# Attention stage: k's terms spread by GpSimd's DMA queue, and earlier projections

**Profiler page.** The page is one execution under the profiler, slowest core; times in us unless marked ns, Lnnn a source line. Parts: engine busy times, 40 slices in busy tenths (PEclk is TensorE's granted clock), DMA queues, the critical chain, the costliest instruction groups (busy, mean ns, idle before and its releaser), DMA issues.

```text
span 748.5 us, 16695 instructions
## 1 busy us (share of the span) xinstructions
PE 589.4 (79%) x6220; PEld 388.6 (52%) x6220; DVE 525.9 (70%) x1414; ACT 387.6 (52%) x691; POOL 227.1 (30%) x300
## 2 busy tenths in 40 slices
PE   2789955543589889898899668888776999999675
PEld 1677743543245344453454357677554465565454
DVE  6998857666465765756542477998889576676695
ACT  4598849200566767667578672231475222222474
POOL 7355665101210201202000231677455112111243
PEclk9999995665599999999999878999999999999999
DMA  9401131002112011021110000000000000000012
GB/s 321 92 4 31 32 136 63 0 1 63 28 39 60 25 48 44 25 64 28 39 52 16 1 1 0 1 0 0 1 1 1 0 1 0 1 0 1 1 42 71
DMA packets 36495, 24.95 MB, mean 33 GB/s; under 512 B 19779, under 2 KB 34629, under 8 KB 36037
## 3 DMA queue, kind: packets, MB, share of 16 engines
q1 hardware_dynamic: 35772, 23.37, 10.9%
q10 hardware_dynamic: 648, 0.59, 0.3%
HBM read 10.32 MB, written 2.10 MB: 17 GB/s over the span
## 4 chain that ended last, share of the span: by engine, by line
PE 38%; DVE 24%; ACT 13%; issue 11%; DVEq 7%; SPq 2%; POOL 2%; POOLq 2%; DMA 0%; ACTq 0%
PE ps L861 6%; ACT z L388 5%; PE ps L1103 3%; PE ps L1098 3%; ACT shared L1169 3%; PE ps L780 3%; DVEq L351 2%; DVE shared L1778 2%; PE ps L840 2%; SPq L432 2%; PE ps L1089 2%; PE ps L1090 2%; DVE st L350 2%; PE ps L833 2%; DVE shared L1783 2%
## 5 line engine op out<-in xcount | busy, mean ns | idle before, releaser
L1243 ACT ACTIVATE shared<-ps 128x1024 f32<-128x1024 f32 x144 | 143.2, 1022 | 67.4 <-PE ps L840 67.2
L369 POOL TENSOR_TENSOR rstd<-arg,minus_half 128x4 f32<-128x4 f32 (+1 forms) x56 | 63.5, 1135 | 263.0 <-DVE arg L357 175.6
L388 ACT ACTIVATE z<-x_tile,shift,rstd 128x128 f32<-128x128 f32 (+1 forms) x192 | 78.2, 483 | 42.0 <-POOL shift L373 41.6
L861 PE MATMUL ps<-shared 128*32 128x512 f32 (+7 forms) x1024 | 85.6, 444 | 12.3 <-DVE shared L1596 12.2
L840 PE MATMUL ps<-shared 36*64 36x448 bf16 (+7 forms) x1024 | 57.8, 298 | 0.0
L861 PEld LDWEIGHTS ps<-shared 128*32 128x32 f32 x1024 | 26.3, 113 | 49.8 <-issue 33.6
L350 DVE BATCH_NORM_STATS2 st<-x_tile 128x6 f32<-128x128 f32 (+1 forms) x224 | 48.4, 277 | 0.2
L517 POOL TENSOR_TENSOR shared<-shared 128x512 f32<-128x512 f32 x32 | 35.5, 1109 | 40.6 <-ACT shared L1160 40.6
L407 PE MATMUL ps<-ident,z 128*128 128x128 f32 x128 | 26.9, 348 | 26.5 <-ACT z L388 25.3
L833 PE MATMUL ps<-mask_add,ident_b 64*64 64x128 bf16 x576 | 36.6, 244 | 13.3 <-DVE att_bias L1702 7.3
L833 PEld LDWEIGHTS ps<-mask_add,ident_b 64*64 64x64 bf16 x576 | 16.6, 105 | 54.1 <-issue 25.8
(11 more groups left out here) (193 smaller groups left out, 1398.7 us busy)
## 6 DMA issues: line engine op xcount, KB each, us to landing
shared<-shared SPq DMA_DIRECT2D x180, 48.0 KB
shared<-in_x_blocks SPq DMA_DIRECT2D x4, 512.0 KB, 5.9
x_tile<-in_x SPq DMA_DIRECT2D x1, 2048.0 KB, 10.4
shared<-shared SPq DMA_DIRECT2D x16, 128.0 KB, 3.0
shared<-in_zeros SPq DMA_DIRECT2D x2, 1024.0 KB, 5.5
out_x<-x_tile SPq DMA_DIRECT2D x8, 256.0 KB, 2.3
late<-in_dft_f SPq DMA_DIRECT2D x1, 768.0 KB, 4.3
shared<-shared ACTq DMA_DIRECT2D x12, 48.0 KB
```

The source lines that it names most:

```text
L369: ins = e.tensor_tensor(rstd[q][:, 0:k, :], arg[q][:, 0:k, :], minus_half[:, 0:k * NT].rearrange("p (k i) -> p k i", k=k), ALU.pow)
L388: ins = e.activation(z[q][:, i, :], x_tile[:, tile(seq(stage, b), i)], ACT.Identity, bias=shift[q][:, i:i + 1], scale=rstd[q][:, 0, i:i + 1])
L861: ins = e.matmul(bank(4)[32 * i:32 * i + 32, KB * j:T], v_pair[q][:, j, 4 * g + i, :], pr_, start=(j == 0), stop=(j == 4))
L1243: e.activation(dst, src, ACT.Exp, scale=SCALE).then_inc(s("p_ready"), 1)
```

**Old kernel.**

| what | value |
|---|---|
| median of 3 runs | 750.36 us |
| the profiled execution's own time | 750.59 us |
| its span in the profile | 748.5 us |
| TensorE, VectorE, ScalarE, GpSimd busy | 79%, 70%, 52%, 30% |
| granted TensorE clock, mean | 0.912 |
| exponentials of the attention (L1243) | 144 x 1022 ns |
| weighing of the values (L861) | 1024 x 444 ns, 12.3 us idle before |

**Reference program.**

```python
x_bigram = jnp.concatenate([x, x_prev], axis=-1)
q1 = (x_bigram @ W1_q).reshape(B, T, H, 4)
q2 = (x_bigram @ W2_q).reshape(B, T, H, 4)
L_q = exterior(q1, q2)
k1 = (x @ W1_k).reshape(B, T, H, 4)
k2 = (x @ W2_k).reshape(B, T, H, 4)
L_k = exterior(k1, k2)
JL_k = L_k @ _J6.T
attn = jnp.einsum('bqhc,bkhc->bhqk', L_q, JL_k) * scale
attn = jnp.where(causal, attn, -jnp.inf)
attn = jax.nn.softmax(attn, axis=-1)
v = (x @ W_v + b_v).reshape(B, T, H, d_head)
out = jnp.einsum('bhqk,bkhd->bqhd', attn, v).reshape(B, T, D)
return out @ W_o + b_o
```

**Change tried.**

`turn_z5` becomes `turn_z7`: the turned rows go to bank 7 and no longer to bank 5, so they wait for the q half of the split and not for the k half. They are turned after unit 3 instead of unit 4, and the four projections stand after units 4, 6, 7 and 8 instead of 6, 7, 8 and 9. The value rows, the output rows and the turn of the attention's rows move back by one unit or less. ScalarE copies z at unit 3 instead of 5, and normalises the rows of b+3 at unit 12 instead of 16. GpSimd issues the twelve transfers of k's terms for every sequence but the first, at the head of its pass and ahead of `add_bias`, `ln_rstd` and `lengths`; the semaphore of the loads becomes two. The starting passes are ordered anew as well.

```diff
@@ load_qk
-                                        ...then_inc(s("qk_loaded"), 16)
+                                        ...then_inc(s("k_loaded" if side == 1 and b > 0 else "q_loaded"), 16)
@@ block.sync
-                for side in range(2):
-                    load_qk(e, b, side, (0, 1) if b > 0 else (0,))
+                load_qk(e, b, 0, (0, 1) if b > 0 else (0,))
+                if b == 0:
+                    load_qk(e, b, 1, (0,))
@@ block.gpsimd, attention
+                    lengths(0, 0)
                     ln_rstd(e, stage, 2, 0)
-                    lengths(0, 0)
                     e.wait_ge(s("att_bias"), 1)
                     add_bias(0, 0)
+                    add_bias(1, 1)
                     lengths(1, 1)
-                    add_bias(1, 1)
                     def body(b, q):
+                        if inside(b + 1):
+                            if b >= 1:
+                                e.wait_ge(s("scored"), UNITS * b)
+                            load_qk(e, b + 1, 1)
                         if inside(b + 2):
                             add_bias(b + 2, q)
-                            lengths(b + 2, q)
                         if inside(b + 3):
                             ln_rstd(e, stage, b + 3, 1 - q)
+                        if inside(b + 2):
+                            lengths(b + 2, q)
@@ TensorE
-            def turn_z5(b, q):
+            def turn_z7(b, q):
                 e.wait_ge(s("z_ready"), B * upd["attn"] + b + 1)
-                if b == 1:
-                    e.wait_ge(s("coord_copied"), 2)
-                elif b > 1:
-                    e.wait_ge(s("k_split"), b)
+                if b > 0:
+                    e.wait_ge(s("q_split"), b)
...
                         scores(b, q, 3)
+                            turn_z7(b + 2, q)
                         scores(b, q, 4)
-                            turn_z5(b + 2, q)
+                            project(b + 2, q, 0, (0,))
                         scores(b, q, 6)
-                            project(b + 2, q, 0, (0,))
+                            project(b + 2, q, 0, (1,))
                         scores(b, q, 7)
-                            project(b + 2, q, 0, (1,))
+                            project(b + 2, q, 1, (2,))
                         scores(b, q, 8)
-                            project(b + 2, q, 1, (2,))
+                            project(b + 2, q, 1, (3,))
                         scores(b, q, 9)
-                            project(b + 2, q, 1, (3,))
@@ ScalarE
-                            if u == 13 and inside(b + 2):
+                            if u == 14 and inside(b + 2):
                                 guess_len(b + 2, q)
-                            if u == 5 and inside(b + 2):
+                            if u == 3 and inside(b + 2):
                                 copy_z(b + 2, q)
-                            if u == 8 and b > 0:
+                            if u == 9 and b > 0:
                                 copy_att(b - 1)
-                            if u == 16 and inside(b + 3):
+                            if u == 12 and inside(b + 3):
                                 ln_norm(e, stage, b + 3, 1 - q)
@@ VectorE
                             copy_coord(b + 2, 0)
+                        if inside(b + 3):
+                            ln_stats(e, stage, b + 3, 1 - q)
+                        if inside(b + 2):
                             copy_coord(b + 2, 1)
                             lines_a(b + 2)
+                            lines_b(b + 2)
                         if b > 0:
                             add_att(b - 1)
-                        if inside(b + 2):
-                            lines_b(b + 2)
                         copy_pv(b, 0)
```

More of the change, by code:

```diff
@@ L422, in stage_gate, with q_loads, k_loads @@
                 e.wait_ge(s("x_updated"), B * upd[stage])
+        def q_loads(b):
+            return 16 * QK_LOADS // 2 * (b + 2)
+        def k_loads(b):
+            return 16 * QK_LOADS // 2 * b
         def load_qk(e, b, side, halves=(0, 1)):
@@ L432, in load_qk @@
                             e.dma_start(qkT[b % 2][first:first + COMPS, :, T * side:T * side + T],
-                                        parts[HALF_ROWS * half:HALF_ROWS * (half + 1), side, x, :]).then_inc(s("qk_loaded"), 16)
+                                        parts[HALF_ROWS * half:HALF_ROWS * (half + 1), side, x, :]).then_inc(s("k_loaded" if side == 1 and b > 0 else "q_loaded"), 16)
         @block.sync
@@ L759, in _ @@
             nt = B * turn["attn"]
-            def turn_z5(b, q):
+            def turn_z7(b, q):
                 e.wait_ge(s("z_ready"), B * upd["attn"] + b + 1)
-                if b == 1:
-                    e.wait_ge(s("coord_copied"), 2)
-                elif b > 1:
-                    e.wait_ge(s("k_split"), b)
+                if b > 0:
+                    e.wait_ge(s("q_split"), b)
                 for i in range(NT):
-                    ins = e.transpose(bank(5)[:, P * i:P * i + P], z[q][:, i, :], ident[:, :])
+                    ins = e.transpose(bank(7)[:, P * i:P * i + P], z[q][:, i, :], ident[:, :])
                 ins.then_inc(s("turned"), 1)
@@ L774, in project @@
                     e.wait_ge(s("turn_bank_free"), nt + b + 3)
-                    if b > 0:
-                        e.wait_ge(s(("q_split", "k_split")[half]), b)
+                    if half == 1 and b > 0:
+                        e.wait_ge(s("k_split"), b)
                 rows = bank((7, 5)[half]).rearrange("p (v s i f) -> p v s i f", v=2, s=2, i=2)
@@ L790, in value_rows @@
                 else:
-                    e.wait_ge(s("coord_copied"), 2 * b + (3 if b > 0 else 1))
+                    e.wait_ge(s("coord_copied"), 2 * b + 3)
                 for j in range(NJ):
@@ L800, in turn_side @@
                 e.wait_ge(s("rows_ready"), b + 1)
[L801 to L804, removed]
+                if side == 0 and b > 0:
+                    e.wait_ge(s("v_copied"), 2 * b)
                 for i in range(NT):
@@ L813, in scores @@
                 if u == 0:
-                    e.wait_ge(s("qk_loaded"), 16 * QK_LOADS * (b + 1))
+                    e.wait_ge(s("q_loaded"), q_loads(b))
+                    if b > 0:
+                        e.wait_ge(s("k_loaded"), k_loads(b))
                 if not (isinstance(b, int) and b == 0 and u < 2):
@@ L919, in _ @@
                             if b == 3:
-                                turn_z5(0, 0)
+                                turn_z7(0, 0)
                             if b == 4:
@@ L929, in _ @@
                     e.matmul(bank(4)[:, 0:C], ones_row[:, :], b_o_row[:, :], start=False, stop=True).then_inc(s("bias_bank"), 1)
-                    turn_z5(1, 1)
-                    value_rows(0, 0)
                     turn_side(0, 0)
                     turn_side(0, 1)
+                    turn_z7(1, 1)
                     project(1, 1, 0, (0, 1))
                     project(1, 1, 1, (2, 3))
+                    value_rows(0, 0)
                     stage_gate(e, stage)
@@ L967, in body @@
                         if inside(b + 2):
-                            project(b + 2, q, 0, (1,))
+                            project(b + 2, q, 1, (2,))
+                        scores(b, q, 8)
+                        if inside(b + 2):
+                            project(b + 2, q, 1, (3,))
                         if not first:
                             turn_att(b - 1)
-                        scores(b, q, 8)
-                        if inside(b + 2):
-                            project(b + 2, q, 1, (2,))
                         scores(b, q, 9)
-                        if inside(b + 2):
-                            project(b + 2, q, 1, (3,))
                         weigh(b, q, 1, 0)
                         scores(b, q, 10)
+                        weigh(b, q, 1, 1)
+                        scores(b, q, 11)
                         if not first:
                             out_rows(b - 1)
-                        weigh(b, q, 1, 1)
-                        scores(b, q, 11)
                         scores(b, q, 12)
                         weigh(b, q, 2)
+                        scores(b, q, 13)
                         if inside(b + 1):
                             value_rows(b + 1, 1 - q)
-                        scores(b, q, 13)
                         scores(b, q, 14)
@@ L1216, in _ @@
                         e.preload_act_table_set("natural_log_exp_and_others")
-                    lead(e, stage, ln_norm)
+                        lead(e, stage, ln_norm, (0,))
+                    else:
+                        lead(e, stage, ln_norm)
                 elif stage == "attn":
@@ L1225, in copy_z @@
                             e.wait_ge(s("v_bank"), b - 1)
-                        e.copy(zT[q][:, 1:1 + T], bank(5)).then_inc(s("turn_bank_free"), 1)
+                        e.copy(zT[q][:, 1:1 + T], bank(7)).then_inc(s("turn_bank_free"), 1)
```

(23 more changed lines are left out.)

**Effect.** Faster: a run takes 2.9% less time than it did.

The kernel after takes 728.62 us, the median of 4 runs (725.95 to 733.06), against 749.95 us before (749.53 to 752.67). The ratio is 0.9714, with a 95% interval of 0.9652 to 0.9776: faster by 2.9%. The profiled run of after was its slowest, 733.06 us with a span of 731.2 us, so the two traces lie 17.3 us apart and the medians 21.3 us.

A forecast was written before the change was run, and what follows sets the result against it. With TensorE busy 26.91 of a pass's 30.37 us, at most some 3 us a pass was winnable. 750.4 - 13 (six passes) + 7 (GpSimd's issues) - 1 (last loads and start) = 743 us, range 730 to 766.

The forecast's parts named there:

- Which way, and where: Attention loop: VectorE finishes in time after earlier projections; chance 0.53 for a kernel faster by over 0.5%.
- What a pass gains: 2.2 us, 13 us in six: Attention loop: TensorE's 1.89 us wait for the output copy goes, plus a few tenths; 2.2 us in each of six passes.
- The prediction's bound of some 3 us a pass: Attention loop: with TensorE busy 26.91 of a pass's 30.37 us, at most some 3 us a pass can be won.
- What GpSimd's issues give back: 7 us: Attention loop: twelve issues on GpSimd at about 1.05 us each cost 1.2 us a pass, 7 us given back.
- The prediction's limit of 0.95 us an issue: Unit 12's normalisation: a GpSimd issue may cost (21 - 6.8 - 2.8)/12 = 0.95 us before ScalarE stalls.
- The start: less than 1 us: Start of the attention stage: the reordered start gives less than 1 us.
- The last loads: 1 us: End of the attention loop: the last loads, split over two queues, land perhaps 1 us sooner.

**Why the prediction missed: the right direction, and three terms of the sum.**

The main cause of the 2.9% is that TensorE gets VectorE's output copy in time. VectorE receives the coordinates' projections earlier, so the lines and the copy behind them are done earlier (the copy by 1.7 us in its pass). TensorE's wait for the copy fell from 1.89 to 0.96 us in a pass, and its clock stayed at the upper level, which is worth another 1.39 us of busy time: together 2.3 of the 3.26 us that such a pass gained. With some 2 us of extra multiplications on VectorE ahead of the copy, and nothing else changed, the pass went from 27.11 back to 30.39 us and the kernel from 728.6 to 745.7 us. A second gain is the start of the stage: alone in the kernel before it took 5.5 us off.

The prediction's sum was 750.4 - 13 (passes) + 7 (stalls from GpSimd's issues) - 1 (last loads and start) = 743 us. In the traces the six passes gave 16.8 us, no stall was there to give back, and the start gave 6.1 us.

- **Which way, and where.** The prediction forecast a faster kernel, won in the attention loop by VectorE's earlier finish. That held. Its 743 us, and the 730 us at which its range began, were too high for the 728.6 us measured.
- **What a pass gains: 2.2 us, 13 us in six.** This was a mis-sized term. It measured 16.8 us in six passes, and 3.26 us in a typical one (30.37 to 27.11). The prediction expected the 1.89 us wait to vanish and a few tenths more. The wait only halved; other idle time fell by 0.94 us, of which 0.66 us was TensorE's wait, ahead of the turn of z, for VectorE to split k's rows into their terms, gone as forecast; and the term left out was the clock. TensorE did the same matmuls in 25.52 us instead of 26.91, since they no longer ran at the lower level (1.2 GHz) behind the wait. The row was there: 27 us of busy time at a granted clock of 0.94, and matmuls of 1.93 us that elsewhere took 1.07. The prediction's bound of some 3 us a pass (30.37 less 26.91 is 3.46) took that busy time as fixed, though the clock had lengthened it.
- **What GpSimd's issues give back: 7 us.** This step failed, and it is the largest miss. It assumed 1.05 us an issue, above SyncE's 0.72, and with it a stall of ScalarE of 1.2 us a pass. An issue took 0.57 us on GpSimd, and ScalarE's normalisation began with no wait. The prediction's limit of 0.95 us an issue was wrong too: it allowed 2.8 us from the last issue to the end of the shift (the offset of the normalisation, GpSimd's last step for it), which ScalarE needs, and the trace has 5.9 us (287.61 to 293.50), 3.19 us of them idle ahead of the shift. The 0.40 us that ScalarE still had to spare, shared by twelve issues, puts the limit at about 0.6 us an issue, an estimate from this trace. So no stall came, but by little. In the kernel before, the same issues left most passes at 30.40 us and the total at a ratio of 1.0026.
- **The start: less than 1 us.** Mis-sized: with nothing but the new start the kernel before took 745.97 us against 751.48. Before, ScalarE had stood 16.8 us waiting for the turn of sequence 1 before it looked at the lengths of sequence 0; the new order does the lengths first. And VectorE's unit rows of sequence 1 had taken 3.20 us beside two bias sums of GpSimd, and took 1.10 us in the kernel after.
- **The last loads: 1 us.** Small, and not seen in the time: TensorE had waited 0.77 us for a DMA ahead of the last sequence and now waits for none there, but the end of the stage as a whole took 0.6 us longer in the trace after.
- **What the prediction did not see: the queue has a side effect.** With k's transfers back on SyncE's queue and all else new the kernel took 736.1 us, and not for the transfers: GpSimd's bias sum then ran beside VectorE's unit rows, which took 2.14 us instead of 1.09, and TensorE waited 1.86 us for them. With the transfers on SyncE's queue and the bias sum held back by one wait, the kernel took 727.9 us (ratio 0.9675, 0.9603 to 0.9746), the same as with the second queue (0.9714, 0.9652 to 0.9776). So the queue as such is no cause of the gain; it kept two instructions apart.

What stays open: the loop's other moves (ScalarE's normalisation at unit 12 instead of 16, VectorE's statistics between the two coordinate copies, the output rows and values a step later) were not run apart from the earlier projections. That the copy must come earlier through earlier coordinates is supported from one side: moving only VectorE's copy ahead of half the lines made the kernel before slower (759.0 us), because ScalarE then waited 1.93 us for the lines.

**What to carry to other kernels.**

Price a wait of TensorE with what follows it: read the durations of the same matmuls behind the wait and elsewhere, and add the difference to the idle time. When an engine hands its work in late, look for what feeds it late; in this kernel, shuffling its own order only moved the wait to another reader. And when taking a task off or onto an engine shifts its other work in time, compare the durations of what now runs beside it: the effect may lie there and not in the task.

**What the runs showed of the hardware that was not expected.**

- A DMA issue on GpSimd took 0.57 us (median 565 ns of 84), less than on SyncE's queue (722 ns) or ScalarE's (740 ns), for transfers of 48 KB within SBUF; the landing came 3.4 us (median) after the issue.
- Three multiplications on VectorE with both inputs in SBUF took 2.14 us instead of 1.09 when a sum of 1.26 us on GpSimd began 0.08 us before them: 1.05 us longer, most of that sum. The Trainium skill says in "SBUF — State Buffer", sections "Who interferes with whom" and "Summary: rules for kernel authors", that a VectorE instruction with two SBUF inputs contends with a GpSimd instruction that reads SBUF, and that the one that starts second is fully held up. The trace nearly agrees: fully held up, the three would have been 1.18 us longer. Beside two such sums (2.80 us, begun 0.08 us before them) at the start of the stage in the kernel before they took 3.20 us, 2.11 us longer.
- In the kernel after, GpSimd stood idle 1.66 to 3.19 us behind its twelve issues, between the power that makes the rstd (L369) and the shift (L373), where a drain stands; without transfers of its own it stood 0.1 us there. With the queue alone changed in the kernel before, 1.15 us of idle time stood at the first drain of the lengths, though the last issue lay more than 10 us back. What the drain waits for was not tested. In the kernel after it lay off the critical path, with 0.40 us to spare in the pass read.
- The length of TensorE's wait does not settle alone whether the clock falls behind it. It fell after 1.89 us in the kernel before and after 3.09 us with the copy made late, and not after 0.96 us in the kernel after. With k's transfers back on SyncE's queue, waits of 1.58, 1.86, 1.58 and 1.57 us at the same place stood in passes with a granted clock of 1.00, 0.94, 1.00 and 0.94. With the copy moved ahead in the kernel before, the sixteen matmuls 2.9 us after the end of a wait of 2.04 us took 1.07 us, the time at the upper level. And in the first pass TensorE waited 2.36 us for the output copy in the kernel before and 2.35 us with the queue alone changed: the eight matmuls right behind took 1.94 us in the one and 1.07 us in the other.
